# Three block tables instead of two, and each expert block's 128 rows fetched by a plain transfer of the sync engine

## The chip, the cores and the metric

The kernel runs on one core of a Trainium2 chip. The metric is the device time of one execution in microseconds (us). A core has five engines that each run their own instruction stream in order: TensorE (PE in the profile, PEld its weight loads), VectorE (DVE), ScalarE (ACT), GpSimd (POOL) and SyncE (SP, which here only starts transfers). Streams meet at semaphores.

## What is computed

Two transformer layers over x of shape (8, 256, 128), that is 2,048 tokens of 128 numbers, 16 heads of 8:

```python
x = x + attn(layernorm(x))            # layer A: q, k, v, softmax per head, Wout, + residual
x = x + ffn(layernorm(x))             # layer B, below

def ffn(x):                           # rotary attention, then a mixture of experts
    x1 = layernorm(x + attention(x)) * g1 + be1
    p = softmax(x1 @ Wg + bg)                        # 8 experts
    topk_p, topk_i = top_k(p, 2);  topk_p /= sum(topk_p)
    h = gelu(x1 @ W1[e] + b1[e]);  y = h @ W2[e] + b2[e]     # FF = 512
    moe = sum over the two chosen e of share_e * y_e
    return layernorm(x1 + moe) * g2 + be2
```

## The kernel before, in words

**Attention.** 16 tasks (layer and batch) run through a software pipeline. In step s, stage `main` (task s) computes transposed scores, exponentials and values, `mid` (task s + 1) computes row scores only to get each row's maximum, `tail` (task s - 1) finishes the output, and `front`/`load` prepare later tasks. A step has 16 head slots h. In slot h PE runs `main_scores(h)` (L579, two 256-column matmuls) and `mid_scores(h)` (L542, two 256-column matmuls: both query tiles of head h); DVE reduces the 128 x 512 result to two maxima (L1132); ACT takes exponentials (L806); `values` (L601) multiplies them by v; `max_rows` (L561) needs POOL's `split_max` (L1407, L1408). The last steps are TASKS - 3, TASKS - 2 and TASKS - 1 (13 to 15).

**Routing.** Tokens are 16 tiles of 128, in four gate parts (`GATE_TILES`: tiles 0-7, 8-11, 12-13, 14-15). For each part DVE picks the two experts of every token (`gate_first`, `gate_second`, L932 to L955). PE then counts, for each token, how many earlier tokens chose the same expert (`count_spots`): one matmul clears the bank (L403), one matmul per earlier tile and later range adds that tile's counts (`count_others`, L390), one adds the counts inside the tile (L408). DVE turns counts into slot numbers (`gate_index`), and POOL scatters each token's row twice, into the two experts' regions of a DRAM tensor `slots` (`send_rows`, L1279, one indirect transfer per tile and choice).

**Block tables.** The sent rows are worked off in NBLK = 39 blocks of 128 rows of one expert. `block_table` (DVE, L1020 to L1049) writes for each block its expert (`expert_of`) and its row numbers in `slots` (`take`). There are two tables: the first NBA = 17 blocks need tiles 0-11, the other 22 need all tiles.

**Blocks.** POOL's `get_rows(k)` (L1297) gathers block k by an indirect transfer into `xg[k % 8]`. It starts four blocks ahead (AHEAD) and stands in POOL's stream between the `send_y` (L1306, the scatter of a block's results). Block 0 waits until all values are done (`pv_ready`: `xg` lies in the memory of the exponentials), for all rows of tiles 0-11 to have landed (`sent_a`) and for table 1. PE's `block_step(k)` is up(k) (L443 bias, L446, L448), the transpose of block k + 2 (`turn_x`, L430), turn_h(k - 1) (L460) and down(k - 2) (L476, L478, L481).

The last task's tail is interleaved with the first blocks: after block_step(0) comes `count_spots(2)`, after block_step(1) `tail_out`, after block_step(3) `tail_x1` (L638), which needs ACT's `unit_last` (L761), which needs POOL's `rstd_last` (L1312 to L1315), which stands in POOL's stream behind get_rows(8). After block_step(6) comes `count_spots(3)`.

**End.** SP reads the block results back in four quarters (L375); PE sums x1 and the two results (`add_up`, L494 to L497), DVE takes statistics (L1082, L1086), POOL the reciprocal root (`last_rstd`, L1320 to L1323), ACT normalises (L769), DVE multiplies by g2 (L1092), POOL adds x (`last_add`, L1329), SP stores.

## Time and profile before

| what | us |
|---|---|
| median of the runs (493.56 to 496.49) | 496.4 |
| the profiled execution | 495.54 |
| its span, first to last instruction | 493.4 |
| PE busy in the span (85%) | 419.1 |
| DVE, ACT, POOL busy (61%, 62%, 62%) | 302.5, 303.7, 307.5 |
| mean granted TensorE clock, share of full | 0.929 |

A row of the timeline is: start, duration, engine, line, operation, output <- inputs, shapes, count, and in brackets how long the engine sat idle before it and what ended that. Consecutive instructions of one line are merged into one row. A matmul of 4-byte numbers can be two instructions. The 2.1 us between the profiled execution's time and its span lie outside the trace.

### The profile page before, as it was taken

The numbers are of one execution on the slowest core, as the hardware profiler recorded it, in microseconds if no ns is written. First come the engines' busy times: TensorE is split into PE (matmuls) and PEld (weight loads), VectorE is DVE, ScalarE is ACT, GpSimd is POOL, SyncE is SP. The second block draws the span as 40 slices with busy tenths as digits, with TensorE's granted clock in tenths as the row PEclk, the third lists the DMA queues.
The fourth block names the chain that finished last, engine by engine and source line by source line (L and its number), as shares of the span: only waits on it lengthen the run. The fifth ranks groups of instructions, "written<-read, shape, count | busy, mean of one in ns | idle before, by whom it ended". The sixth has DMA issues, their size and how long they took to land. (4 is left out here: it accounts for less than half of the span.)

```text
span 493.4 us, 10981 instructions
## 1 busy us (share of the span) xinstructions
PE 419.1 (85%) x3511; PEld 327.5 (66%) x3511; DVE 302.5 (61%) x784; ACT 303.7 (62%) x682; POOL 307.5 (62%) x466
## 2 busy tenths in 40 slices
PE   2589998999999999999998888539599999999450
PEld 1366776777777777777776656329499898998110
DVE  3587776777777778788779682623266554554140
ACT  4637786787878887878775663411356566665040
POOL 8647535755877965787573663662547777775181
PEclk9999999999999999999999996755799999999785
DMA  4488648757266223222312100010111111111411
GB/s 112 119 256 236 208 155 248 225 137 225 70 182 197 86 66 66 83 49 86 99 54 65 42 23 28 29 43 16 34 34 48 55 51 46 40 54 33 170 43 43
DMA packets 36443, 47.57 MB, mean 96 GB/s; under 512 B 5923, under 2 KB 28962, under 8 KB 36386
## 3 DMA queue, kind: packets, MB, share of 16 engines
q1 hardware_dynamic: 32836, 40.04, 27.8%
q0 software_dynamic: 3552, 6.84, 4.7%
q8 instruction: 30, 0.49, 0.4%
q14 instruction: 25, 0.20, 0.2%
HBM read 24.10 MB, written 23.22 MB: 96 GB/s over the span
## 5 line engine op out<-in xcount | busy, mean ns | idle before, releaser
L1132 DVE TENSOR_REDUCE negmax<-bank 128x2 f32<-128x512 f32 x256 | 169.6, 685 | 65.6 <-PE bank L542 65.2
L806 ACT ACTIVATE probs<-bank 128x512 f32<-128x512 f32 x256 | 144.6, 596 | 36.0 <-PE bank L579 34.6
L579 PE MATMUL bank<-qstack,kstack 128*128 128x256 f32 x512 | 122.7, 323 | 1.4 <-DVE negmax L1132 0.8
L542 PE MATMUL bank<-kstack,qstack 96*128 96x256 f32 x512 | 106.0, 292 | 5.7 <-DVE negmax L1132 3.8
L579 PEld LDWEIGHTS bank<-qstack,kstack 128*128 128x128 f32 x512 | 79.2, 192 | 35.9 <-ACT probs L806 20.1
L542 PEld LDWEIGHTS bank<-kstack,qstack 96*128 96x128 f32 x512 | 80.4, 194 | 9.9 <-issue 3.6
L601 PE MATMUL bank<-probs,vones 128*18 128x256 f32 x1024 | 69.4, 389 | 0.0
L1306 POOL DMA_INDIRECT expert_out<-probs,qk x39 | 38.7, 991 | 23.6 <-DVE probs L1075 15.1
L1297 POOL DMA_INDIRECT probs<-slots,qk x39 | 38.0, 974 | 13.7 <-issue 10.6
L737 ACT ACTIVATE probs<-bank 128x512 f32<-128x512 f32 x39 | 23.3, 598 | 36.1 <-PE bank L448 36.1
L1056 DVE TENSOR_TENSOR kstack<-bank,kstack 128x128 fp32r<-128x128 f32 x39 | 11.3, 291 | 54.4 <-ACT kstack L728 54.4
L791 ACT ACTIVATE qstack<-bank 32x128 fp32r<-32x128 f32 x128 | 34.3, 268 | 12.0 <-PE bank L561 9.8
L601 PEld LDWEIGHTS bank<-probs,vones 128*18 128x18 f32 x1024 | 24.0, 98 | 21.7 <-issue 1.5
L1066 DVE TENSOR_TENSOR kstack<-bank,kstack 128x512 fp32r<-128x512 f32 x39 | 26.9, 691 | 9.1 <-ACT kstack L746 4.9
L1407 POOL TENSOR_SCALAR mt<-negmax 128x16 fp32r<-128x16 f32 x32 | 7.1, 220 | 34.5 <-DVE negmax L1132 33.7
L476 PE MATMUL bank<-w2s,kstack 128*128 x156 | 28.5, 305 | 0.0
L1279 POOL DMA_INDIRECT slots<-rows,index x16 | 16.2, 1015 | 15.0 <-DVE tags L966 10.7
L799 ACT ACTIVATE zT<-bank 128x256 f32<-128x256 f32 x32 | 12.3, 384 | 21.0 <-PE bank L601 21.0
L460 PE MATMUL bank<-ident,probs 128*128 128x128 f32 x156 | 24.8, 284 | 0.0
L1376 POOL TENSOR_TENSOR qk<-qk,rope 128x512 f32<-128x512 f32 x8 | 10.3, 1291 | 22.7 <-DVE qkp L1124 22.7
L746 ACT ACTIVATE kstack<-bank 128x512 fp32r<-128x512 f32 x39 | 23.5, 602 | 1.3 <-PE bank L460 1.2
L481 PE MATMUL bank<-w2s,kstack 128*128 x156 | 23.8, 275 | 0.0
(189 smaller groups left out, 792.4 us busy)
## 6 DMA issues: line engine op xcount, KB each, us to landing
slots<-rows SPq DMA_DIRECT2D x17, 520.0 KB, 4.8
qk_parts<-parts SPq DMA_DIRECT2D x16, 512.0 KB, 2.7
qstack<-qk_parts SPq DMA_DIRECT2D x48, 128.0 KB
kstack<-qk_parts SPq DMA_DIRECT2D x192, 32.0 KB
w_raw<-L_ffn_W SPq DMA_DIRECT2D x16, 256.0 KB, 4.9
w1h<-expert_out SPq DMA_DIRECT2D x4, 512.0 KB, 5.2
out<-probs SPq DMA_DIRECT2D x4, 256.0 KB, 2.3
x<-L_attn_x SPq DMA_DIRECT2D x1, 896.0 KB, 5.1
```

The source lines that it names most:

```text
L460: mm = nc.tensor.transpose(ht_bank[k % 2][:, c * P:c * P + P], hs[k % NX][:, c * P:c * P + P], ident[:])
L476: nc.tensor.matmul(y_bank[k % 2][:, 0:2 * D], hh[k % NX][:, c * P:c * P + P], w2s[:, e, c].rearrange("p a d -> p (a d)"), start=(c == 0), ...
L481: mm = nc.tensor.matmul(y_bank[k % 2][:, 0:D], hl[k % NX][:, c * P:c * P + P], w2s[:, e, c, 0, :], start=False, stop=(c == FC - 1))
L542: mm = nc.tensor.matmul(row_bank(mid, h)[:, i * SEQ:i * SEQ + SEQ], q[0:BIAS_ROW, h // GH, i * P:i * P + P], k[0:BIAS_ROW, h, :], start=Tr ...
L579: mm = nc.tensor.matmul(st_bank[n % 3][:, i * SEQ:i * SEQ + SEQ], kstack[main % 3][:, head, i * P:i * P + P], qstack[main % 3][:, head // ...
L601: mm = nc.tensor.matmul(pv_bank[QUAD * j:QUAD * j + 2 * VCOLS, half * SEQ:half * SEQ + SEQ], vones[t % NV][:, i, GH * half + j, odd * VCOL ...
L791: last = nc.scalar.activation(qstack[t % 3][BIAS_ROW:P, 2 * half + g, i * P:i * P + P], front_bank[at:at + SLOT, 0:P], ACT.Copy)
L806: nc.scalar.activation(probs[:, n % NP].rearrange("p i t -> p (i t)"), st_bank[n % 3][:], ACT.Exp, scale=SCALE).then_inc(exp_done, 1)
L1066: nc.vector.tensor_tensor(hl[k % NX], ht_bank[k % 2][:], hh[k % NX].bitcast(F32), ALU.subtract).then_inc(hl_done, 1)
L1132: nc.vector.tensor_reduce(negmax[mid % 2][:, h, :], row_bank(mid, h)[:].rearrange("p (i t) -> p i t", i=QT), AX.X, ALU.max, negate=True).t ...
L1297: pool.indirect_dma_start(xg[k % NG], None, slots_dram, bass.IndirectOffsetOnAxis(ap=take[:, k:k + 1], axis=0)).then_inc(xg_in[k % NG], 16)
L1306: pool.indirect_dma_start(y_dram, bass.IndirectOffsetOnAxis(ap=give[:, k:k + 1], axis=0), ys[k % NY], None, bounds_check=TOP * TOKENS - 1, ...
```

## The change

**Row fetches.** `get_rows` moves from POOL to SP. For block k SP waits, reads `take[0, k]` (the block's first row number) into a register, and starts a plain transfer of 128 consecutive rows of `slots`. SP runs the 39 in order after its last bias transfer; a slot of `xg` is reused when its block of eight earlier is done.

**Three tables.** PHASES replaces NBA: blocks 0-8 need tiles 0-7, blocks 9-16 tiles 0-11, the rest all tiles.

```diff
-NBA = (TOP * 12 * P - EXPERTS * (P - 1)) // P + 1
+PHASES = ((8, 9), (12, 17), (16, 39))
...
+                def get_rows(k):
...
+                    if k == 0:
+                        sp.wait_ge(pv_ready, GROUPS * TASKS)
+                    for n, (tiles, _) in enumerate(PHASES):
+                        if k == (PHASES[n - 1][1] if n else 0):
+                            sp.wait_ge(sent[n], 16 * TOP * (tiles - (PHASES[n - 1][0] if n else 0)))
+                            sp.wait_ge(table_ready, n + 1)
+                    if k >= NG:
+                        sp.wait_ge(xtr_done, k - NG + 1)
+                        sp.wait_ge(place_done, k - NG + 1)
+                        sp.wait_ge(y_done, k - NG + 1)
+                    row = sp.value_load(take[0:1, k:k + 1], min_val=0, max_val=EXPERTS * REGION + (EXPERTS - 2) * P)
+                    sp.dma_start(xg[k % NG], slots_dram[bass.ds(row, P), :]).then_inc(xg_in[k % NG], 16)
```

Sync engine after the change, from its last transfers of before (the two `bias_parts`) on; `qk` holds the table, `probs` holds `xg`:

```order
L371 DMA kstack<-bias_parts 2x4096
L371 DMA qstack<-bias_parts 2x1024
L387 TENSOR_LOAD qk
L387 ISA x2
L388 ISA
L388 DMA probs<-slots 128x130
L387 TENSOR_LOAD qk
L387 ISA x2
L388 ISA
L388 DMA probs<-slots 128x130
```

The register read, three small instructions and the transfer repeat 39 times; before, the stream went from the bias transfers straight to the read-back of the results.

**Counts.** DVE keeps a running sum over tiles (`earlier`), and `count_spots` is two matmuls.

```diff
+                    for i in range(tiles.start, tiles.stop):
+                        last = nc.vector.tensor_tensor(earlier[:, i + 1], earlier[:, i], sel[:, i], ALU.add)
...
-                    count_others(part, slice(0, tiles.start))
                     pe.wait_ge(picked, part + 1)
-                    count_others(part, tiles)
+                    nc.tensor.matmul(spot[part][:, tiles.start:b], before[:, 1, :], earlier[:, tiles.start:b], start=True, stop=False)
```

TensorE around `count_spots(2)`, before (from the transpose in block_step(0) to block_step(1); `qkp` holds the picks):

```order
L430 MATMUL bank<-ident,probs 128x128
L623 MATMUL bank<-ident,z 128x128 x2
L403 MATMUL bank<-before 128x16
L390 MATMUL bank<-qkp,before 128x16 x12
L390 MATMUL bank<-qkp,before 128x8
L408 MATMUL bank<-qkp,before 128x16
L419 TENSOR_LOAD qk
```

and after (`v_raw` holds `earlier`):

```order
L439 MATMUL bank<-ident,probs 128x128
L632 MATMUL bank<-ident,z 128x128 x2
L419 MATMUL bank<-v_raw,before 128x16
L420 MATMUL bank<-qkp,before 128x16
L428 TENSOR_LOAD qk
```

Thirteen matmuls of `count_others` and the clearing one have become a single matmul, and the wait for the picks now stands ahead of all of them.

**GpSimd's stream.** Without the fetches it shortens; before, from the scatters of tiles 8-11 on (`probs<-slots` are fetches, `expert_out` results):

```order
L1279 DMA slots<-parts,index 17408x130 x3
L1297 DMA probs<-slots,qk 128x130 x6
L1279 DMA slots<-rows,index 17408x130 x2
L1279 DMA slots<-probs,index 17408x130 x2
L1297 DMA probs<-slots,qk 128x130 x2
L1306 DMA expert_out<-probs,qk 4096x128
L1297 DMA probs<-slots,qk 128x130
L1312 TENSOR_SCALAR rstd<-mv 128x2
```

and after:

```order
L1303 DMA slots<-parts,index 17408x130 x3
L1303 DMA slots<-rows,index 17408x130 x2
L1303 DMA slots<-probs,index 17408x130 x2
L1312 DMA expert_out<-probs,qk 4096x128
L1318 TENSOR_SCALAR rstd<-mv 128x2
```

All nine fetches ahead of `rstd_last` are gone, three of them behind the scatters of tiles 12-13. The scatters of tiles 0-7 are also spread anew over the last three steps: ahead of `split_max(1)` in step 14 stand two scatters where five stood.

```diff
                     if s == TASKS - 2:
-                        send_rows(0, 4, 8)
+                        send_rows(0, 2, 6)
                     if s == TASKS - 1:
-                        send_rows(1, 5, 8)
+                        send_rows(1, 2, 8)
...
                     if s == TASKS - 2:
-                        send_rows(1, 0, 5)
+                        send_rows(1, 0, 2)
```

On DVE, step 15 runs `block_table(0)` in slot 1, ahead of `gate_first(1)`, where two `last_base` stood; PE's `count_spots(1)` moves from slot 6 to 4; `gate_shares` and `gate_alt` of part 1 go ahead of `tail_z`; `block_table(1)` stands in slot 9, and a third one follows `gate_index(3)`.

**Row scores.** `mid_scores(h)` is one 512-column matmul: query tile h % 2 against both heads of a pair, instead of both tiles against one head.

```diff
-                        for i in range(QT):
-                            mm = nc.tensor.matmul(row_bank(mid, h)[:, i * SEQ:i * SEQ + SEQ], q[0:BIAS_ROW, h // GH, i * P:i * P + P],
-                                                  k[0:BIAS_ROW, h, :], start=True, stop=True)
+                        nc.tensor.matmul(row_bank(mid, h)[:], q[0:BIAS_ROW, h // GH, i * P:i * P + P],
+                                         k[0:BIAS_ROW, two:two + 2, :], start=True, stop=True).then_inc(s_ready, 1)
```

**End.** The first quarter's sum is two DVE additions in place of PE's three matmuls, and the addition of x moves from POOL (`last_add`) to DVE, behind the product with g2:

```diff
+                    if q == 0:
...
+                        link(nc.vector.tensor_tensor(to, y_rows[:, 0:BT, 0], y_rows[:, 0:BT, 1], ALU.add))
+                        link(nc.vector.tensor_tensor(to, to, rows[:, 0:BT, 0:D], ALU.add))
...
+                    nc.vector.tensor_tensor(xf[q], xf[q], x[:, q * BT:q * BT + BT, :], ALU.add).then_inc(y_out_ready, 1)
```

## Rows read from the trace of the kernel before

**Rows 1.** The page: the span, and PE's busy tenths in 40 slices.

```profile
span 493.4 us, 10981 instructions
...
PE   2589998999999999999998888539599999999450
```

**Rows 2.** Timeline of TensorE in a steady attention step, two head pairs of matmuls.

```profile
151.30 0.40 PE L542 MATMUL bank<-kstack,qstack 96*128 96x256 f32 x2
151.54 0.40 PE L579 MATMUL bank<-qstack,kstack 128*128 128x256 f32 x2
```

**Rows 3.** Groups by line and shape: `mid_scores`, count, busy and mean, idle before and releasers.

```profile
L542 PE MATMUL bank<-kstack,qstack 96*128 96x256 f32 x512 | 106.0, 292 | 5.7 <-DVE negmax L1132 3.8 <-DMA kstack<-qk_parts 1.6
```

**Rows 4.** Timeline of VectorE in the last attention step.

```profile
293.17 1.28 DVE L989 TENSOR_TENSOR x<-x,be_all 128x512 f32<-128x512 f32 x2
...
297.34 0.19 DVE L955 TENSOR_TENSOR qkp<-qkp 128x32 f32<-128x32 f32 x1
...
310.38 0.13 DVE L1020 COPY totals<-bank 128x8 f32<-128x8 f32 x1
...
314.22 0.15 DVE L1049 TENSOR_SCALAR used_rows<-used 128x1 f32<-128x1 f32 x1
```

**Rows 5.** Timeline of TensorE in the last attention step.

```profile
297.86 0.65 PE L561 MATMUL bank<-ident,mt 128*32 128x128 f32 x8 [3.28 <-POOL mt L1408]
...
300.88 1.91 PE L601 MATMUL bank<-probs,vones 128*18 128x256 f32 x16
...
303.84 2.83 PE L390 MATMUL bank<-qkp,before 128*128 128x40 f32 x24
...
315.49 1.06 PE L601 MATMUL bank<-probs,vones 128*18 128x256 f32 x16
```

**Rows 6.** Timeline of GpSimd, then TensorE: the first fetch and the first block.

```profile
325.47 0.99 POOL L1297 DMA_INDIRECT probs<-slots,qk  x1 [2.09 <-issue]
...
328.05 0.47 PE L430 MATMUL bank<-ident,probs 128*128 128x128 f32 x1 [11.50 <-DMA probs<-slots,qk]
```

**Rows 7.** DMA issues from 300 us on: KB each, median us from issue to landing.

```profile
out<-probs SPq DMA_DIRECT2D x4, 256.0 KB, 2.3
probs<-slots,qk POOLq DMA_INDIRECT x39, 2.5
```

**Rows 8.** Timeline of TensorE: `count_others` of part 2.

```profile
333.20 5.70 PE L390 MATMUL bank<-qkp,before 128*128 128x16 f32 x26
```

**Rows 9.** Timeline of GpSimd, then TensorE: `rstd_last` and the matmul that waits for it.

```profile
351.71 0.21 POOL L1312 TENSOR_SCALAR rstd<-mv 128x2 f32<-128x2 f32 x1
...
354.22 0.69 PE L638 MATMUL bank<-ident,res 128*128 128x128 f32 x2 [5.38 <-ACT res L761]
```

**Rows 10.** Timeline of TensorE and VectorE: counts of part 3 and the last pick.

```profile
364.71 3.72 PE L390 MATMUL bank<-qkp,before 128*128 128x24 f32 x32
...
366.42 0.17 DVE L955 TENSOR_TENSOR qkp<-qkp 128x16 f32<-128x16 f32 x1
```

**Rows 11.** Timeline of TensorE: the first W1 matmul of blocks 8, 15, 22 and 38.

```profile
372.91 0.39 PE L446 MATMUL bank<-w1h,kstack 128*128 x1
...
391.44 0.39 PE L446 MATMUL bank<-w1h,kstack 128*128 x1
...
408.99 0.39 PE L446 MATMUL bank<-w1h,kstack 128*128 x1
...
450.38 0.39 PE L446 MATMUL bank<-w1h,kstack 128*128 x1
```

**Rows 12.** Timeline of the end: last sum, last statistics, last root, last addition.

```profile
473.95 1.02 PE L497 MATMUL bank<-w1h,ident 128*128 128x512 f32 x2
...
476.71 0.38 DVE L1086 BATCH_NORM_AGGREGATE mv<-bn 128x2 f32<-128x6 f32 x4
...
478.20 0.19 POOL L1320 TENSOR_SCALAR rstd<-mv 128x4 f32<-128x4 f32 x1
...
482.79 1.26 POOL L1329 TENSOR_TENSOR probs<-probs,x 128x512 f32<-128x512 f32 x1 [1.14 <-DVE probs L1092]
```

More of the change, by code:

```diff
@@ L153, in build @@
         fill_set, filled = sem("fill_set"), sem("filled")
-        sent_a, sent_b, shares_ready = sem("sent_a"), sem("sent_b"), sem("shares_ready")
+        sent = [sem(f"sent{i}") for i in range(len(PHASES))]
+        shares_ready = sem("shares_ready")
         b_split, b_out, b_in, ones_set = (sem(n) for n in ("b_split", "b_out", "b_in", "ones_set"))
@@ L383, in _ @@
                 pe.wait_ge(consts_in, 16)
-                def count_others(part, tiles):
-                    for i in range(tiles.start, tiles.stop):
-                        a, b = max(i + 1, GATE_TILES[part].start), COUNT_TO[part]
-                        if a < b:
-                            nc.tensor.matmul(spot[part][:, a:b], before[:, 1, :], sel[:, i].unsqueeze(1).broadcast_to([P, b - a, EXPERTS]),
-                                             start=False, stop=False)
                 def count_spots(part):
@@ L715, in _ @@
                     block_step(k)
-                for q in range(QUARTERS):
+                for q in range(1, QUARTERS):
                     add_up(q)
@@ L768, in unit @@
                         n = q * BT + i
-                        last = nc.scalar.activation(xf[q][:, i, :], sum_bank[q][:, i * D:i * D + D], ACT.Identity,
+                        last = nc.scalar.activation(xf[q][:, i, :], sums[q][:, i * D:i * D + D], ACT.Identity,
                                                     scale=rstd2[:, 0, n:n + 1], bias=rstd2[:, 1, n:n + 1])
@@ L1200, in _ @@
                             if h == 0: gate_scores(1)
-                            if h == 1:
-                                for q in range(QUARTERS // 2):
-                                    last_base(q)
+                            if h == 1: block_table(0)
                             if h == 2:
@@ L1215, in _ @@
                                 nc.vector.memset(ones_rows[0:2].bitcast(F32), 1.0).then_inc(ones_set, 1)
+                                for q in range(QUARTERS // 2):
+                                    last_base(q)
                             if h == 12: x1_rows(tail)
@@ L1482, in _ @@
                         send_rows(1, 8, 12)
-                for k in range(AHEAD):
-                    get_rows(k)
                 for k in range(NBLK + 3):
-                    get_rows(k + AHEAD)
                     if k == 1:
```

124 lines of the change are left out of this document (57 added, 67 removed).

## The prediction

> **What bounds the kernel now.** I read the page's slices first: PE is over 90% busy through the steady attention steps and again through the blocks, and half idle or worse in slices 26, 27 and 29 (308 to 333 us, 345 to 358 us) and from slice 38 on [rows 1]. So the two long stages are PE's, and a change that only relieves other engines can gain little there. The gain must come from the seam between them, from 293 to 373 us, and from the end, after 455 us. The chain of waits and the timelines then say what the holes in the seam wait for.
>
> The seam has five costs. In step 15 PE stands 3.28 us for POOL's row maxima, which wait behind scatters in POOL's stream [rows 5]. In the same step it spends 2.83 us on counting [rows 5]. The last values end at 315.49 + 1.06 = 316.55, and the first block's transpose starts at 328.05, after 11.50 us of idle PE: POOL must first finish its scatters of tiles 8-11, see them land (2.09 us) and issue a fetch (325.47, 0.99) [rows 5, 6]. Counting for tiles 12-13 takes 5.70 us [rows 8]. Then PE waits 5.38 us for the normalisation of the last attention rows, which began only at 351.71 because POOL was busy with fetches [rows 9].
>
> In the blocks the step is 2.507 us where PE does not wait (391.44 to 408.99, seven steps), but 77.47 us from block 8 to block 38, 30 steps, is 2.582 each [rows 11]. POOL is why: each block costs it a fetch and a scatter, both about 0.99 busy plus 0.30 to the next, together near 2.58. PE falls back by that much and waits for rows now and then.
>
> **The change part by part.** The profiled execution is 495.54 us: its span of 493.4 and 2.1 outside it. It lies 0.9 under the median of 496.4.
>
> *Row scores.* A pair of 256-column matmuls takes 0.24 us (151.30 to 151.54) [rows 2]. At 2.4 GHz 512 columns are 0.213 us, so joining them saves between 0 and 0.027 us each, 0 to 6.9 us over 256. I take 0.005 each, 1.3 us, because the step's waits on ACT and DVE stay. Against it, head 0 now waits for the columns of two heads: all such waits were 1.6 us [rows 3], and I charge 0.5. Sum: 0.8 saved, with bounds of 1.6 lost and 6.9 gained.
>
> *Last attention step.* The 3.28 us wait mostly goes, since two scatters instead of five stand ahead. But it does not become a gain: DVE is late next. It now runs a whole block table before the second gate part. The table of before takes 310.38 to 314.37, 4.0 us for 17 operations [rows 4]; one operation more makes 4.2. Before, the picks ended at 297.53, with 1.28 us of `last_base` and 0.30 of waiting in between [rows 4]. So the picks end at 297.53 - 1.58 + 4.2, plus four running sums of about 0.22 each, that is 301.05. In step 13 eight more running sums (1.7 us) delay DVE, while PE counts less and POOL has two scatters fewer; I carry 0.9 of delay: 302. PE waits for this in slot 4, counts in 0.4, and has the rest of its step before it: from 300.88 to 316.55 is 15.67, less 3.05 for the old counting [rows 5], 12.6. The values end at 302.4 + 12.6 = 315.0, against 316.55.
>
> *First block.* Tiles 0-7 are then long sent, and SP waits only for the values. What follows is the register read and the transfer. A transfer of SP lands 2.3 us after its issue (256 KB), an indirect fetch 2.5 [rows 7]; with 65 KB here I take 2.3. The read and its small instructions have no row on SP. PE does the same read once a block and its step still is 2.507 us [rows 11], so the bounds are 0 and 2.5; I take 0.5, near the low end, because PE's step shows no gap for it. With 0.2 for semaphores, block 0 starts at 318.0 instead of 328.05: **10.0 us gained** (8 to 10.5).
>
> The Trainium skill (DMA: Bandwidth & Descriptors, section on latency and other measured facts) states a floor of about 600 ns for such a register load. By it the sum would be 0.1 us smaller, an estimate, if one read is on the path; no run here shows it yet.
>
> *From the first block to the last attention row.* Before, 328.05 to 354.22, 26.2 us. The 5.70 us of counting [rows 8] become two short matmuls, but PE now waits for DVE's picks, about 1.7 us after it arrives; that leaves 4.0. On POOL three fetches of 0.99 + 0.30 between the scatters and the root disappear [rows 6, 9], 3.8 more, as POOL is what the root waits for. **7.8 us gained**; with the first part alone it is 4.0.
>
> *Counts of tiles 14-15.* 3.72 us of matmuls [rows 10], but the last pick comes at 366.59, 1.9 us after they begin, and two running sums follow (0.4) and 0.4 of counting: the count ends at 367.4 instead of about 368.5. **1.1 gained.**
>
> *Blocks.* POOL keeps one transfer of 1.28 us per block and is no longer near the limit. SP has one read and one issue per step and may run eight blocks ahead. So the step goes to PE's 2.507: 77.47 - 30 x 2.507 = **2.2 gained**. Blocks 9 and 17 wait for tables 2 and 3 and their scatters; these are finished several steps ahead of PE, which by the step time reaches block 9 some 28 us after block 0, so they cost nothing. Had they no cover, the landing of a scatter, 2 us, would show.
>
> *End.* Four additions of 1.26 leave POOL, of which the last lies wholly on the path, and DVE pays 0.64 for one of that size (1.28 for two) [rows 4, 12]. From the last sum (474.97) to the last addition (484.05) it took 9.08. Of this POOL was 1.1 late (statistics at 477.09, root begun at 478.20) and the last addition costs 0.6 less [rows 12]: 7.4 remain. The last of three sums comes earlier than the last of four, but the second quarter's rows land later than the first's; I take 1.1. **2.8 gained**, between 0.6 and the 5.0 of four whole additions.
>
> Sum: 0.8 + 10.0 + 7.8 + 1.1 + 2.2 + 2.8 = 24.7. 495.54 - 24.7 = **470.8 us**.
>
> **The rivals.**
>
> *The first block is no earlier.* If the read and first transfer take as long as POOL's fetch did, or something else holds the first block, the 10.0 us are lost and 14.7 stay: 480.8. For it: the landing of 2.3 us is measured on other transfers. Against it: 8.9 of the 11.50 us of idle are scatters and their landing, on which block 0 no longer depends [rows 6].
>
> *Every block pays for its register read.* The kernel reads one number at a time. If this is not run ahead but lies in each block, 39 x 0.5 = 19.5 us come back and the time is 490.3. For it: the read waits for a done block, and the transfer waits for the read. Against it: that block is eight earlier, four steps or 10 us of lead even for the transpose two blocks ahead. The Trainium skill (same page and section) says of these loads that compilers unroll them fourfold to spread their floor of 600 ns, which speaks against reading singly; by that floor 39 reads would be 23.4 us and the time 494.2, an estimate.
>
> *SP becomes the bound, slower than before.* If read, issue and waiting on SP exceed the step, each block takes SP's time p: the cost is 38 x (p - 2.507). From p = 3.16 us the whole 24.7 are gone, and at 3.4 the time is about 505. For it: nothing shows a register-addressed transfer of SP. Against it: SP's transfers were issued with 0.35 to 0.4 us each, so the read would have to take over 2.7, more than the step in which PE hides its own.
>
> **How the numbers follow.** The forecast, 462 to 476, has 0.66: below it are the extremes of the row scores (+5.6), the end (+2.2) and the read (+0.5). The first rival with milder forms of it (step 15 longer by some us, only one half of the 7.8) gives 476 to 482: 0.14. Below 462: 0.07. The second rival, 482 to 500: 0.08, half of it within 1% of before. Slower: 0.05. The range is 462 to 482 and leaves 0.20 out. One per cent, about 5 us, is what a measurement of this kernel can tell from no change. Faster: 0.66 + 0.14 + 0.07 + 0.04 = 0.91; same 0.04; slower 0.05.
>
> **What would show it.** Right: the first transpose of a block at about 318, with its idle before it near 3 us; `tail_x1` about 18 us later; blocks 8 to 38 in 75 to 76 us; no PE wait for rows there; last addition about 7.4 us after the last sum. PE should show a new wait in step 15, released by the running sums. Wrong: PE waits on rows in many blocks (second rival), an SP period over 2.5 us (third), or an attention step that changes by more than 0.4 us, as the row scores then weigh more than I gave them. What could upset it most is DVE: it takes over work in steps 13 and 15 and at the end, and each operation there is linked to the next.

## The result, and the profile after

The changed kernel takes 469.25 us (median of four, 468.37 to 470.04) against 495.39 for the kernel before, timed beside it: a ratio of 0.9475, with a 95% interval of 0.9434 to 0.9517. The profiled execution is 470.04 us with a span of 468.2, where the one before was 495.54 with 493.4. The forecast was 470.8. The sum came out within 2 us, but its terms did not: about 5.7 us too much was expected along the way, and 6.1 us came at a place that the sum had left out. One execution of the kernel before, of 780.01 us in a later session, was in the slow state, and no median here counts it.

Seven points cut both spans into stages. All are read from timelines: the first logits matmul of the second layer, the end of the last values, the first transpose of a block, `tail_x1` of the last attention step, the start of the last counting matmul, the end of the last sum, and the end of the last addition. The last column is what the prediction said of each stage.

| stage, us | before | after | difference | predicted |
|---|---|---|---|---|
| start to first logits of layer 2 | 201.66 | 201.71 | +0.05 | -0.8 |
| to the end of the values | 114.89 | 116.05 | +1.16 | -1.55 |
| to the first transpose of a block | 11.50 | 3.48 | -8.02 | -8.5 |
| to `tail_x1` | 26.17 | 18.34 | -7.83 | -7.8 |
| to the last counting matmul | 14.06 | 12.86 | -1.20 | -1.1 |
| to the end of the last sum | 106.69 | 104.32 | -2.37 | -3.3 |
| to the end of the last addition | 9.08 | 8.23 | -0.85 | -1.7 |
| to the end of the span | 9.35 | 3.21 | -6.14 | 0 |
| span | 493.4 | 468.2 | -25.2 | -24.7 |

The page of the changed kernel, answering to [rows 1], with PE's granted clock in tenths of full speed below it:

```profile
span 468.2 us, 10479 instructions
...
PE   2488999999999999999999779585788999999480
...
PEclk9999999999999999999999979987888999999866
```

The seam is shorter, but slices 23 and 24 (257 to 281 us) read 7, where the slices of that time read 8 before: an attention step ahead of the seam has become worse.

**The seam.** TensorE's timeline, answering to [rows 5, 6, 8, 9] (start, duration, engine, line, operation, then in brackets the idle time ahead and what ended it):

```profile
304.85 0.62 PE L419 MATMUL bank<-v_raw,before 128*128 128x40 f32 x2 [5.03 <-DVE v_raw L970]
...
316.70 1.06 PE L610 MATMUL bank<-probs,vones 128*18 128x256 f32 x16
321.24 0.48 PE L439 MATMUL bank<-ident,probs 128*128 128x128 f32 x1 [3.48 <-DMA probs<-slots]
...
327.47 0.39 PE L419 MATMUL bank<-v_raw,before 128*128 128x16 f32 x2 [1.33 <-DVE v_raw L970]
...
339.58 0.69 PE L647 MATMUL bank<-ident,res 128*128 128x128 f32 x2 [2.60 <-ACT res L770]
...
352.22 0.37 PE L419 MATMUL bank<-v_raw,before 128*128 128x24 f32 x2 [2.48 <-DVE v_raw L970]
```

The 3.28 us for POOL's row maxima are gone. In their place PE waits 5.03 us for VectorE's running sums, as forecast. The 11.50 us ahead of the first block are 3.48, and `tail_x1` waits 2.60 instead of 5.38.

**The fetches.** SP's own instructions by line, answering to [rows 7]: each block's read of the row number and its transfer (minimum, median and maximum in ns, then first and last start):

```profile
L387 SPq TENSOR_LOAD <-qk x39: 262/267/466, 317.8 to 421.4; - x39
L387 SPq FUSED_REGOPS  x39: 152/152/181, 318.3 to 421.7; - x39
...
L388 SPq DMA_DIRECT2D probs<-slots x39: 337/338/384, 318.8 to 422.2; - x39
...
DMA to landing us min/median/max: 1.7/1.8/2.6
```

From the end of the values (317.76) to the first issue (318.77) the read costs 1.0 us, and the landing follows. For the blocks, `up` of block 8 and of block 38, answering to [rows 11]:

```profile
357.42 0.40 PE L455 MATMUL bank<-w1h,kstack 128*128 x1
...
433.11 0.39 PE L455 MATMUL bank<-w1h,kstack 128*128 x1
```

That is 75.69 us for 30 steps, 77.47 before, and PE waits nowhere in them for rows.

**The end.** Timelines of TensorE, VectorE and GpSimd, answering to [rows 12], then the closing instructions of the program by line (L295 is the block that holds all engines; `DRAIN` is the last thing an engine does before the common end):

```profile
455.74 1.02 PE L506 MATMUL bank<-w1h,ident 128*128 128x512 f32 x2
461.80 0.20 POOL L1329 TENSOR_TENSOR rstd<-rstd 128x4 f32<-128x4 f32 x1
464.30 0.69 DVE L1116 TENSOR_TENSOR probs<-probs,x 128x512 f32<-128x512 f32 x1
...
L295 POOLq DRAIN  x1: 6208/6208/6208, 461.8 to 461.8; - x1
...
L295 SPq DRAIN  x1: 7/7/7, 467.5 to 467.5; - x1
```

and the same closing rows of the kernel before, where the block is line 292:

```profile
L292 POOLq DRAIN  x1: 10455/10455/10455, 482.8 to 482.8; - x1
...
L292 SPq DRAIN  x1: 7/7/7, 486.6 to 486.6; - x1
```

Here lies what the prediction left out. Before the change SP has its last store landed and is through at 486.6, but the program ends at 493.4, when POOL's drain is over: 482.8 + 10.455 = 493.3, that is 9.2 us after POOL's last addition (484.05). After the change POOL's last operation ends at 462.00 and the drain at 468.0, 6.0 us later, 0.5 after SP. POOL issued 110 indirect transfers before (32 scatters, 39 fetches, 39 results) and 71 now.

### The profile page after: what moved, and what is told of

Read it like the earlier page. It is cut to its first block, busy times and chain, and to the rows that moved or that the text cites. A ratio compares the mean times of both kernels' runs of the same rounds, so it can differ in the third digit from the quotient of the medians.

```text
span 468.2 us, 10479 instructions
## 1 busy us (share of the span) xinstructions
PE 401.1 (86%) x3153; PEld 290.2 (62%) x3153; DVE 312.9 (67%) x831; ACT 303.4 (65%) x682; POOL 264.5 (56%) x423
## 4 chain that ended last, share of the span: by engine, by line
PE 55%; POOL 14%; DVE 12%; issue 6%; DMA 5%; SPq 4%; ACT 2%; POOLq 0%; ACTq 0%; DVEq 0%
PE bank L588 10%; PE bank L610 8%; PE bank L552 8%; PE bank L455 4%; DVE negmax L1157 3%; PE bank L485 3%; PE bank L469 3%; PE bank L490 3%; PE bank L530 3%; PE bank L452 2%; PE bank L570 2%; PE bank L457 2%; PE bank L626 1%; POOL parts L1387 1%; DMA qk_parts<-parts 1%
## 5 line engine op out<-in xcount | busy, mean ns | idle before, releaser
L552 PE MATMUL bank<-kstack,qstack 96*128 96x512 f32 x256 | 105.3, 417 | 9.1 <-DVE negmax L1157 5.5
L588 PEld LDWEIGHTS bank<-qstack,kstack 128*128 128x128 f32 x512 | 83.4, 193 | 38.6 <-ACT probs L815 20.1
L552 PEld LDWEIGHTS bank<-kstack,qstack 96*128 96x128 f32 x256 | 49.7, 195 | 13.9 <-issue 7.8
L764 ACT ACTIVATE probs<-bank,probs 128x128 f32<-128x128 f32 x39 | 14.3, 368 | 11.5 <-PE bank L490 11.5
```

The source lines that it names most:

```text
L552: nc.tensor.matmul(row_bank(mid, h)[:], q[0:BIAS_ROW, h // GH, i * P:i * P + P], k[0:BIAS_ROW, two:two + 2, :], start=True, stop=True).the ...
L588: mm = nc.tensor.matmul(st_bank[n % 3][:, i * SEQ:i * SEQ + SEQ], kstack[main % 3][:, head, i * P:i * P + P], qstack[main % 3][:, head // ...
```

## The experiments

The theory after this reading: fetching on SP gains at four places (first block, `tail_x1`, blocks, and a shorter drain); the attention steps lost what step 13 lost; and the end gained through POOL's drain. The rivals stand with each run. All runs start from the changed kernel. The first logits of the second layer come at 202.4 to 206.5 us in these runs, against 201.7 in the two profiles above. In all of them PE's granted clock is half for some 3 to 10 us of the first 100 us, and in the two profiles above nowhere there. The kernel before is 1 to 4 us longer in the same sessions too (medians of 496.56, 499.56 and 498.54). The sessions ran on different chips, so the chip is not ruled out as the reason. So ratios are to the kernel before of the same session, and stages are compared from that first logits matmul on.

| run | median us | ratio (95%) | logits to values end | to first transpose | to `tail_x1` | to last count | to last sum | to last addition | to end |
|---|---|---|---|---|---|---|---|---|---|
| changed kernel | 469.25 | 0.9475 (0.9434-0.9517) | 116.05 | 3.48 | 18.34 | 12.86 | 104.32 | 8.23 | 3.21 |
| fetches on POOL | 489.59 | 0.9860 (0.9805-0.9915) | 115.62 | 10.40 | 22.15 | 13.40 | 107.88 | 7.13 | 6.42 |
| blocks 17-38 on POOL | 472.20 | 0.9454 (0.9385-0.9523) | 115.71 | 3.17 | 18.25 | 11.61 | 104.22 | 8.24 | 4.97 |
| end as before | 473.83 | 0.9502 (0.9422-0.9582) | 116.17 | 3.09 | 18.43 | 11.63 | 104.56 | 8.55 | 6.24 |
| last roots on ACT | 470.86 | 0.9433 (0.9402-0.9463) | 115.35 | 3.41 | 19.66 | 13.01 | 104.33 | 6.00 | 2.75 |
| part 0 counted by PE | 469.52 | 0.9468 (0.9411-0.9524) | 111.69 | 3.35 | 18.34 | 12.88 | 104.35 | 8.25 | 3.18 |
| first table later | 467.56 | 0.9432 (0.9383-0.9480) | 113.38 | 2.93 | 18.25 | 11.58 | 104.33 | 8.27 | 3.22 |
| both of these | 468.03 | 0.9442 (0.9368-0.9515) | 110.01 | 3.26 | 18.23 | 14.82 | 104.39 | 8.24 | 3.19 |
| scatters as before | 472.69 | 0.9458 (0.9420-0.9497) | 116.14 | 3.31 | 17.84 | 13.18 | 104.86 | 7.46 | 3.26 |
| two tables | 476.83 | 0.9575 (0.9542-0.9608) | 111.46 | 11.98 | 17.83 | 13.23 | 104.67 | 7.66 | 3.24 |
| three reads | 472.93 | 0.9460 (0.9397-0.9522) | 116.09 | 4.07 | 19.40 | 11.59 | 104.53 | 8.18 | 3.22 |
| scores by head | 472.47 | 0.9428 (0.9343-0.9513) | 116.08 | 3.23 | 18.34 | 12.95 | 104.58 | 8.28 | 3.24 |
| table later, roots on ACT | 467.42 | 0.9357 (0.9325-0.9389) | 113.66 | 3.12 | 18.81 | 15.81 | 104.31 | 6.07 | 2.73 |

**Fetches back on POOL.**

```diff
-                    row = sp.value_load(take[0:1, k:k + 1], ...)
-                    sp.dma_start(xg[k % NG], slots_dram[bass.ds(row, P), :]).then_inc(xg_in[k % NG], 16)
+                    pool.indirect_dma_start(xg[k % NG], None, slots_dram, bass.IndirectOffsetOnAxis(ap=take[:, k:k + 1], axis=0)
+                                            ).then_inc(xg_in[k % NG], 16)
...
+                for k in range(AHEAD):
+                    get_rows(k)
```

> The changed kernel with the 39 fetches put back on POOL as indirect transfers, four ahead, as before; three tables, order and end stay. Theory (the place of the fetches is what brought the first block forward): POOL's last scatter of tiles 8 to 11 ends at 325.2 in the changed kernel, so the first fetch lands near 328 and the first transpose stands at about 328 instead of 321.2 (+6.8); from there to tail_x1 POOL's fetches stand ahead of rstd1 again, 22 to 26 us instead of 18.3 (+4 to +8); blocks 8 to 38 take 77.5 instead of 75.7 (+1.8). Sum +12 to +16: 481 to 486 us. Rival (the third table did it, the engine that fetches does not matter): first transpose within 2 us of 321, total 469 to 473.

Measured 489.59 us, four more than the upper expectation; three of them are the later start. TensorE's timeline and the closing row:

```profile
331.12 0.47 PE L419 MATMUL bank<-ident,probs 128*128 128x128 f32 x1 [10.40 <-DMA probs<-slots,qk]
...
353.27 0.69 PE L627 MATMUL bank<-ident,res 128*128 128x128 f32 x2 [5.09 <-ACT res L750]
```

```profile
L295 POOLq DRAIN  x1: 9742/9742/9742, 478.1 to 478.1; - x1
```

The wait ahead of the first block is back at 10.40 (+6.9) and the one of `tail_x1` at 5.09 (stage +3.8). From block 8 to block 38 it takes 78.09 us (371.80 to 449.89), +2.4. And a part came that was not in the expectation: the span ends 6.42 us after the last addition instead of 3.21. POOL's last operation ends at 478.69, and the drain at 478.1 + 9.742 = 487.8, 9.15 us later, as in the kernel before, which also had 110 indirect transfers. The rival, that the third table alone brought the first block forward, falls. One thing is moved together here: POOL's first fetch starts at 328.49, right behind its last scatter of tiles 8-11. No run puts fetches on POOL ahead of these scatters, so whether the engine or the place in POOL's stream counts is not separated.

**Blocks 17 to 38 fetched by POOL**, as a dose between the two: 93 indirect transfers.

```diff
-                for k in range(NBLK):
+                for k in range(PHASES[1][1]):
                     get_rows(k)
```

with the indirect `get_rows` of before on POOL for the rest, under semaphores of their own.

> The changed kernel with blocks 17 to 38 (22 of 39) fetched by POOL through indirect transfers, blocks 0 to 16 by SP as now. Theory D: POOL then issues 93 indirect transfers instead of 71, its closing drain is 0.084 x 22 = 1.8 us longer (7.8 after its last operation instead of 6.0); first block near 321 as now; blocks 8 to 38 lose up to 1.7 us again since POOL pays a fetch and a scatter per block there. Sum +1.8 to +3.5: 471 to 473 us. Rival (the drain does not count transfers): 6.0 us after POOL's last operation, +0 to +1.7. The first block alone carries the gain of the move in either case: first transpose and tail_x1 as in the changed kernel, within 1 us.

```profile
L296 POOLq DRAIN  x1: 8005/8005/8005, 462.3 to 462.3; - x1
```

POOL's last operation ends at 462.54, the drain at 470.3: 7.8 us, as expected. The three counts lie on a line: 71 give 6.0, 93 give 7.8, 110 give 9.2, which is 0.08 us for each indirect transfer. The blocks cost nothing here: block 8 to 38 takes 75.71 us, so from block 17 on POOL's fetch and scatter per block stay hidden. (The stage from `tail_x1` to the last count is 1.3 us shorter here, and in the next run, because PE's clock stayed full there; see "Both edits".) The first block and `tail_x1` stand as in the changed kernel, so SP is needed for the early fetches and for the drain, not for the pace of the late blocks.

**The end as before.**

```diff
-        sums = (first_sum, banks[6], banks[0], banks[1])
+        sums = (banks[7], banks[6], banks[0], banks[1])
...
-                    nc.vector.tensor_tensor(xf[q], xf[q], x[:, q * BT:q * BT + BT, :], ALU.add).then_inc(y_out_ready, 1)
...
+                    nc.gpsimd.tensor_tensor(xf[q], xf[q], x[:, q * BT:q * BT + BT, :], ALU.add).then_inc(y_out_ready, 1)
```

> The changed kernel with the end as before: PE sums the first quarter too, and the four additions of x go back to POOL. Theory D (POOL's closing drain decides the end: it runs from POOL's last operation and takes about 0.084 us for each indirect transfer POOL issued; 9.2 us after the last addition with 110 of them before, 6.0 us with 71 after): with 71 transfers and POOL's last operation being the last addition again, the span ends 6.0 to 6.2 us after that addition instead of 3.2; read-back issue to last addition returns from 23.1 to about 24.9. Sum +4.5 to +5: 473 to 475 us. Rival (the prediction's own account: the additions and the first sum are all that the end changed, 1.8 as the traces show them): 470.5 to 471.5, and the span ends about 3.2 us after the last addition, or 9.3 as before the change.

```profile
L295 POOLq DRAIN  x1: 7270/7270/7270, 463.6 to 463.6; - x1
```

The last addition on POOL ends at 464.86 and the drain at 470.9: 6.0 us, for 71 transfers again. So the span ends 6.24 us after the last addition, not 3.21 and not 9.35. In the stages the old end costs 3.6 us (0.24 + 0.32 + 3.03), a little less than expected; the additions alone, the prediction's account, are 0.3 of it. This splits the 6.14 us of the closing stage: 3.2 come from 39 transfers fewer, as with the fetches on POOL (6.42 against 3.21), and 3.0 from POOL's work ending ahead of the last addition.

**The last roots off POOL.** ScalarE takes the square root (and one more on a scratch value ahead of the quarters), VectorE the reciprocal; POOL ends with its last scatter.

```diff
-                for q in range(QUARTERS):
-                    last_rstd(q)
...
+                    nc.scalar.activation(rstd2[:, 0, tiles], rstd2[:, 0, tiles], ACT.Sqrt).then_inc(root_done, 1)
...
+                    link(nc.vector.reciprocal(rstd2[:, 0, tiles], rstd2[:, 0, tiles]))
```

> The changed kernel with the inverse roots of the last norm taken from POOL: ScalarE takes the square root, VectorE its reciprocal and the product with the mean, so POOL does nothing after its last scatter of results (issued at 439.66 in the changed kernel). Theory D (POOL's closing drain, 6.0 to 6.2 us with 71 indirect transfers, runs from POOL's last operation and sets the end): the drain now ends near 447, far ahead of the end; the span ends with the last store, about 2.5 to 2.7 us after the last addition instead of 3.2, and that addition comes 1 to 2 us earlier since POOL's 2.6 us for the last root become about 1. Sum -1.5 to -2.5: 467 us. Rival (the drain waits for something else than POOL's own work): the span ends 3.2 us or more after the last addition still.

```profile
L296 POOLq DRAIN  x1: 7258/7258/7258, 443.2 to 443.2; - x1
...
L296 SPq DRAIN  x1: 7/7/7, 469.2 to 469.2; - x1
```

The drain is through at 450.5 and no longer matters: the span ends 2.75 us after the last addition, with SP. The last sum is 6.00 us from that addition instead of 8.23. That is 2.7 us over both stages. The median does not show them (470.86; the ratio's interval overlaps the changed kernel's), as `tail_x1` came 1.3 later and the start 3.2. Ahead of that `tail_x1` PE's granted clock is half from 323.1 to 336.8 here, and in the changed kernel from 319.1 to 325.9 and 329.3 to 332.7.

**Part 0 counted by PE**, to test step 13. PE's count of part 0 is one matmul per tile again, and the running sums of tiles 0-7 and `gate_shares(0)` go behind `gate_index(0)`.

```diff
...
-                            if h == 8: gate_shares(0)
                             if h == 9: gate_index(0)
+                            if h == 12:
+                                gate_shares(0)
+                                dve.wait_ge(picked, 1)
+                                link(add_before(0))
```

> The changed kernel with part 0 (tiles 0 to 7) counted by PE as before, its running sums and gate_shares(0) behind gate_index(0) at head 12 of the third-last step. Theory (the DVE work put ahead of index 0, 1.57 us of running sums and 0.72 us of shares, made max_rows late, and PE's waits there the half clock behind): index is ready near 269.5 instead of 272.2, no stretch at half clock from 272 to 278, logits matmul of that step near 274 instead of 279.0, half to all of it carried through the next steps: 464 to 466 us. Rival A (it is absorbed in the last step by the counts of part 1): logits matmul early as said, but the end of the values at 317 to 318 still and 468.5 to 469.5 us. Rival B (the half clock has another cause): index early, half clock stays, gain under 2.7 us.

TensorE's and VectorE's rows of step 13 in the changed kernel (first the running sums and the index on VectorE, then the row maxima that wait for it, a values group and the logits):

```profile
265.69 1.57 DVE L970 TENSOR_TENSOR v_raw<-v_raw,qkp 128x8 f32<-128x8 f32 x8
...
271.42 0.78 DVE L1025 CAST index<-spots 128x8 int32<-128x8 f32 x2
```

```profile
272.25 0.66 PE L570 MATMUL bank<-ident,mt 128*32 128x128 f32 x8 [1.40 <-DVE index L1025]
...
274.85 1.91 PE L610 MATMUL bank<-probs,vones 128*18 128x256 f32 x16
...
278.96 0.61 PE L655 MATMUL bank<-wg_sb,x1t 128*128 128x8 f32 x4 [0.19 <-ACT x1t L859]
```

and in this run:

```profile
273.26 0.43 PE L577 MATMUL bank<-ident,mt 128*32 128x128 f32 x8 [0.56 <-DVE index L1041]
...
278.39 0.51 PE L662 MATMUL bank<-wg_sb,x1t 128*128 128x8 f32 x4
```

Step 13, from one logits matmul to the next, takes 20.02 us before, 25.26 after, and 21.38 here (257.01 to 278.39). The granted clock between 274 and 278 us is 0.50 in the changed kernel, half of 2.4 GHz. It fell at 271.3, in the third of three waits in quick succession (1.35, 1.55 and 1.40 us), and rose at 278.1; here it is 1.00 from 270 to 282. The runs agree: all that keep the running sums ahead of the index have 3 us or more at half clock between 270 and 284, and neither run with part 0 counted by PE has any. The theory holds, and the gain is carried: the values end 4.4 us earlier after the first logits. The median stays at 469.52 mainly because the run started 3.4 us later. This is one case in which only the stages tell what an edit does.

**The first table later**, to test step 15.

```diff
...
-                            if h == 1: block_table(0)
...
-                            if h == 5: gate_index(1)
+                            if h == 5:
+                                gate_index(1)
+                                block_table(0)
```

> The changed kernel with block_table(0) moved from head 1 of the last attention step to behind gate_index(1) (the totals of part 0 in a tile of their own). Theory (the 4 us of the first table stand ahead of the picks of part 1, and PE waits 5.03 us for their running sums): the picks begin near 297.3 instead of 301.2, PE's wait for the running sums falls from 5.0 to 1 to 1.5 us, the values end 3 to 4 us earlier (near 314), the table is ready before them; 465 to 466.5 us. Rival (another wait takes its place: POOL's scatters, or ScalarE's exponentials): the wait is gone but the values end at 316.5 to 318, 468 to 469.5 us.

```profile
303.38 0.39 PE L419 MATMUL bank<-v_raw,before 128*128 128x40 f32 x2 [2.35 <-DVE v_raw L970]
...
313.88 0.44 PE L647 MATMUL bank<-ident,res 128*128 128x128 f32 x2 [2.17 <-POOL res L1349]
```

The wait falls from 5.03 to 2.35 us and the stage to the end of the values by 2.7, less than the 3 to 4 expected: in part the rival is right, since a new wait of 2.17 us for POOL's normalisation stands at `tail_x1` of this step. Step 15 is 18.03 us instead of 20.42. In it PE's clock stays full between 300 and 312 us, where the changed kernel has half clock from 302.0 to 308.8, so part of the gain may be the clock's. From the first logits on the run is 4.5 us shorter, but 1.3 of this lie between `tail_x1` and the last count, where the edit does nothing (next run).

**Both edits.** The two diffs above together.

> The two edits together (part 0 counted by PE with its shares at head 12; the first table behind gate_index(1)). Theory: they lie one behind the other on the path, so their gains add: 460 to 463 us. Rival (both feed the same late chain, DVE's work for part 1): no more than the larger of the two, 464 to 466 us.

The values end 6.0 us earlier than in the changed kernel, of 7.0 that the two gains make, so most of both stands as far as there. But the median is 468.03, and the stage from `tail_x1` to the last count takes 14.82 us instead of 12.86 (and 11.58 with the later table alone). PE's clock in that stage, in windows of this run (length, busy time and count of PE, PEld, DVE, ACT and POOL, then granted clock, DMA share, GB/s):

```profile
336.00:340.00 4.00, 4.00 (x22) 3.78 (x21) 2.70 (x7) 2.48 (x7) 1.07 (x1) 0.63 0.12 33
340.00:344.00 4.00, 4.00 (x17) 3.51 (x17) 1.23 (x7) 1.37 (x4) 0.98 (x1) 0.52 0.14 37
```

PE is busy throughout, at little over half clock, after its 2.63 us wait at `tail_x1`. In four other runs with a wait of 2.61 to 2.63 us there (first table later, end as before, blocks 17-38 on POOL, three reads) the clock stayed full behind it and the stage took 11.6 us. The changed kernel itself lies between, with 0.63 in the second of these windows:

```profile
340.00:344.00 4.00, 3.91 (x19) 3.15 (x18) 2.44 (x9) 2.73 (x8) 1.07 (x1) 0.63 0.07 17
```

Its half clock lasts from 339.6 to 343.0, and the stage takes 12.86; the runs with part 0 by PE, roots on ACT and scores by head have the same there, with 12.9 to 13.0. Which of these happens differs from run to run; what decides it stays open. So a difference of 1 to 3 us in this stage is not put down to an edit here. The start, 1.8 us later, is the rest of what the median hides.

**Scatters of tiles 0-7 as before.**

```diff
                     if s == TASKS - 2:
-                        send_rows(0, 2, 6)
+                        send_rows(0, 4, 8)
...
-                        send_rows(1, 0, 2)
+                        send_rows(1, 0, 5)
```

> The changed kernel with the scatters of tiles 0 to 7 spread over the steps as before (five ahead of split_max(1) in the last but one step). Theory (in the last attention step VectorE's chain to the running sums of part 1 is the path; POOL's scatters are not): the 3.3 us wait of max_rows for POOL comes back, PE's wait for the running sums shrinks from 5.0 to about 1.8, and the values end within 0.7 us of the changed kernel's; total 468.5 to 471 us. Rival (the spread is a gain of its own): the values end 2.5 to 3.3 us later, 472 to 473 us.

```profile
306.19 0.42 PE L570 MATMUL bank<-ident,mt 128*32 128x128 f32 x8 [3.06 <-POOL mt L1408]
...
309.66 0.62 PE L419 MATMUL bank<-v_raw,before 128*128 128x40 f32 x2 [1.78 <-DVE v_raw L970]
```

POOL's wait is back with 3.06, the wait for the running sums shrinks to 1.78, where 1.8 was expected, and the values end at the same place (116.14 against 116.05). The median of 472.69 lies above the expectation with a start that is 4.7 us later. The new spread of the scatters gains nothing where VectorE's chain is the path.

**Two tables.** The first table is written behind `gate_index(1)` again.

```diff
-PHASES = ((8, 9), (12, 17), (16, 39))
+PHASES = ((12, 17), (16, 39))
```

> The changed kernel with two tables as before (blocks 0 to 16 need tiles 0 to 11, the rest all), the fetches still plain transfers of SP. Theory (the third table is what lets SP start the first block at the end of the values): SP must wait for the scatters of tiles 8 to 11, the last of which ends on POOL at 325.2 in the changed kernel; 2.1 to land, 1.0 for SP's read, 2.4 to land again: first transpose at 330 to 331 instead of 321.2; tail_x1 then follows in about 16.5 instead of 18.3 since POOL and the counts are ahead of it. Sum +6 to +8: 475 to 477 us. Rival (only the engine of the fetches mattered): first transpose within 2 us of 321, 469 to 471 us.

```profile
326.87 0.48 PE L439 MATMUL bank<-ident,probs 128*128 128x128 f32 x1 [11.98 <-DMA probs<-slots]
```

The wait ahead of the first block is 11.98 us, longer than before the change. It came at 326.87 and not at 330: without a table ahead of the picks the values end 4.6 us earlier, and the scatters too. So the third table saves 8.5 us of waiting. Of the 4.6, it costs 3.5 in step 15 (20.42 against 16.96); the other 1.1 stand in step 13 (25.26 against 24.11), where half clock lasts 3.4 us here and 6.8 in the changed kernel. From the first logits to the end of the span the run with two tables is 3.6 us longer. The rival, that only the engine matters, falls: in these runs the first block's wait is gone only with both, the move to SP and the third table.

**Three reads per block.**

```diff
+                    for _ in range(READS):
+                        sp.value_load(take[0:1, k:k + 1], ...)
                     row = sp.value_load(take[0:1, k:k + 1], ...)
```

> The changed kernel with three register reads per block on SP instead of one (the same number, read again). One read and its small instructions took 0.45 to 0.5 us in the changed kernel's rows (0.267 + 0.152 + 0.018). Theory (reads run ahead of PE, only the first is on the path): first transpose 0.9 us later, blocks 8 to 38 still 75 to 76 us, SP about 1.9 us per block; total 469.5 to 471 us. Rival (every block pays for its reads): 39 x 0.9 = 35 us more, 500 to 505 us.

SP's first transfers, merged, in this run:

```profile
321.82 7.10 SPq L391 DMA_DIRECT2D probs<-slots  x4
```

The first issue comes 2.1 us after the values (319.71) instead of 1.0, so a read costs 0.55 us on the path. The stage to the first transpose grows by only 0.6, as that transfer landed sooner. SP needs (7.10 - 0.34) / 3 = 2.25 us per block, still under PE's step, and block 8 to 38 takes 75.73 us (359.75 to 435.48): none of these blocks pays. The first ones do: the transpose of block 1 waits 1.71 us for its rows where it waited 0.78 for VectorE. `tail_x1` comes 1.06 later after the first transpose, with half clock up to 335.3.

**Row scores by head.**

```diff
-                        nc.tensor.matmul(row_bank(mid, h)[:], q[0:BIAS_ROW, h // GH, i * P:i * P + P],
-                                         k[0:BIAS_ROW, two:two + 2, :], start=True, stop=True).then_inc(s_ready, 1)
+                        for i in range(QT):
+                            mm = nc.tensor.matmul(row_bank(mid, h)[:, i * SEQ:i * SEQ + SEQ], q[0:BIAS_ROW, h // GH, i * P:i * P + P],
+                                                  k[0:BIAS_ROW, h, :], start=True, stop=True)
```

> The changed kernel with the row scores as before: two 256-column matmuls per head, one head at a time. Theory (the merged matmuls gain 0.1 us per steady step, and the wait for two heads' stacks costs about 1.1 us at the start, net near 0): steady steps back from 16.41 to 16.5 us, the first logits matmul of the second layer within 0.5 us of the changed kernel's, total 468 to 471 us. Rival A (the merging carries part of the gain, up to the 6.9 us of the prediction's bound): 472 to 476 us. Rival B (the wait for two heads costs): 466 to 468 us.

A step of the first layer, from the transposes of `xn` to the next ones, takes (188.18 - 122.13) / 4 = 16.51 us here and (185.57 - 119.92) / 4 = 16.41 in the changed kernel; before the change it was 16.51. A step of the second layer is 17.35 in both. The third set of these transposes comes at 23.40 here and 24.91 there. Against the kernel before, the changed kernel is 1.49 us late at that set (23.42), 1.07 two steps on (52.53 against 51.46), and makes up about 0.1 per step until it is level at 202.7. So the merged matmuls save 0.1 us per step of one layer, and the wait for two heads takes it back at the start; the median, 472.47, is above the expectation by a start that is 2.7 us later, so the point of the first logits could not be compared. The group of the changed kernel by line, answering to [rows 3]:

```profile
L552 PE MATMUL bank<-kstack,qstack 96*128 96x512 f32 x256 | 105.3, 417 | 9.1 <-DVE negmax L1157 5.5 <-DMA kstack<-qk_parts 3.2
```

3.2 us wait for stacks where 1.6 did.

**The first table later, and the last roots on ACT.** The fastest that these runs point to.

> The edit before together with the first block table behind gate_index(1) (own totals for part 0). If both gains stand apart (table 1.7 us in the medians and about 4.5 in the stages after the start; root 1.5 to 2.5): 464 to 466 us, the fastest of all. Rival (the seam's half clock takes the table's gain back, as it did with two edits there): 466.5 to 468 us.

467.42 us, within the rival's range, but with a ratio of 0.9357 and an interval of 0.9325 to 0.9389, which lies wholly below the changed kernel's 0.9434 to 0.9517: about 1.2% faster, though the two were timed in different sessions, and the run with the later table alone (467.56, interval 0.9383 to 0.9480) is not told apart from it. In the profiled execution, the longest of the four, half clock after `tail_x1` took back 3 us, as the rival has it (15.81 against 12.86); the four times spread from 465.29 to 470.80.

## Why the prediction came out, point by point

**Row scores** (0.8, bounds -1.6 to 6.9). Measured: nothing net at the first logits of the second layer (+0.05). The direction of both parts was right. The wait for two heads cost 1.1 us as carried into the steady steps, where 0.5 was charged, and the steps won back 1.0 and not 1.3.

**Last attention step: the failed step.** "In step 13 eight more running sums (1.7 us) delay DVE, while PE counts less and POOL has two scatters fewer; I carry 0.9 of delay." The delay carried into step 15 was 3.8 (logits of step 14 at 295.74, 291.98 before). The running sums (1.57) were sized rightly, but `gate_shares`, moved ahead of the index, adds 0.7, and the two casts to the index take 0.78 instead of 0.26: the second ends at 272.20, beside a GpSimd operation (L1419) that ends at 272.17. So the index is 2.7 late, and PE's waits came with half clock until 278. The prediction counted the first of these costs alone, and no clock. The run with part 0 counted by PE gives 3.9 of step 13's 5.2 back. Step 14 is 1.4 us shorter than before, which leaves the 3.8. The rest of the term holds: with 3.8 in place of 0.9 the values would end at 317.9, and they end at 317.76. The new wait stood where it was forecast, behind the picks, and the removed POOL wait was indeed worth nothing.

**First block** (10.0). Measured 6.8 in absolute time. 2.8 of the difference is the term above; the fetch itself is 3.48 instead of 3.0, since the read costs 1.0 up to the issue and not 0.7, and from the issue to the transpose it takes 2.47 and not 2.3. The Trainium skill (DMA: Bandwidth & Descriptors, section on latency and other measured facts) states some 600 ns for such a load, and the 0.55 per additional read agrees with it; a load's own row is 0.267.

**First block to `tail_x1`** (7.8): 7.83. The fetches on POOL account for 3.8 of it, as the first run shows; the other 4.0 are left for the counts, as forecast, but no run puts the counting matmuls back. **Counts of tiles 14-15** (1.1): 1.2, with 4.0 us at half clock in this stage before and 3.4 after; at full clock throughout, as in four of the runs, the changed stage takes 11.6.

**Blocks** (2.2): 1.8 from block 8 to 38, and no wait for rows; the step from block 8 to 9 takes 3.09 us, the others about 2.5. Before, PE waited for rows twice on this way, 0.44 us at 386.9 and 0.91 at 413.3. The rival in which every block pays falls by the run with three reads. That POOL's pace was the cause holds only in part: with blocks 17 to 38 on POOL nothing is lost.

**End** (2.8). By its own account it was 1.8: 0.85 from the last sum to the last addition instead of 1.7, and 0.94 from the read-back's issue to the last sum (15.77 to 14.83) instead of 1.1. What was missed is the stage behind it: 9.35 us from the last addition to the end of the span, taken as fixed. It was POOL's drain, and it fell by 6.14. Nothing in the argument spoke of it, though the row of L292 was in the trace.

So the total was near by luck: 3.6 us too hopeful over the attention steps, 0.5, 0.9 and 0.85 at the fetch, the blocks with the sums, and the last quarter, against 6.1 not seen at the end.

## What to carry to other kernels

Follow the chain to the end of the span, not to the last useful operation: an engine that issues many indirect transfers may have a closing drain that lasts microseconds, and then both its number of transfers and the moment of its last small operation count. When a step is moved on an engine that stands ahead of TensorE, price the work put in front of the one result that TensorE waits for, and add the slower clock that may follow its waits. Where runs start differently, compare stages from a common point, and look at the granted clock in each; medians hid gains of 2.7 us (roots on ACT) and 4.4 us (part 0 counted by PE) here.

## What was not expected of the hardware

POOL's closing drain lasts 6.0 us with 71 indirect transfers issued, 7.8 with 93 and 9.2 with 110, wherever POOL's last operation lies (with 71: 6.0 after 462.00 in the changed kernel, 6.0 after 464.86 with the old end, 5.95 after 444.51 with the roots on ACT). The transfers added were all fetches of one size, so whether their number or their bytes count is open.

Two small POOL operations took three times as long beside VectorE's last multiplications. GpSimd's rows of the third and fourth quarter's root, and VectorE's beside the latter:

```profile
455.62 0.19 POOL L1326 TENSOR_SCALAR rstd<-mv 128x4 f32<-128x4 f32 x1 [0.56 <-DVE mv L1109]
455.87 0.19 POOL L1327 TENSOR_SCALAR rstd<-mv 128x4 f32<-128x4 f32 x1
...
459.36 0.54 POOL L1326 TENSOR_SCALAR rstd<-mv 128x4 f32<-128x4 f32 x1 [1.91 <-DVE mv L1109]
459.96 0.66 POOL L1327 TENSOR_SCALAR rstd<-mv 128x4 f32<-128x4 f32 x1
```

```profile
459.19 0.66 DVE L1115 TENSOR_TENSOR probs<-probs,g_all 128x512 f32<-128x512 f32 x1
459.88 0.69 DVE L1116 TENSOR_TENSOR probs<-probs,x 128x512 f32<-128x512 f32 x1
```

Each POOL operation ends as a VectorE one does (459.90 and 459.85, 460.62 and 460.57), and 0.8 us of the end go there. The Trainium skill (GPSIMD Engine Reference, section on specifications) says that POOL and VectorE share their way to SBUF and collide where a VectorE instruction has two SBUF inputs; both rows here have two, and the trace agrees. A GpSimd operation that had begun before such a row was not lengthened: L1328 at 456.15 took 1.02 us beside the row that began at 456.63. In the run with the fetches on POOL only one of the last operations is caught so (0.55 instead of 0.20), and the last addition comes 7.13 us after the last sum, not 8.23. The rest of that difference is VectorE's: its last statistics begin 1.21 us after the last sum in the changed kernel, behind the two operations of an earlier quarter, and 0.58 after it there. With the additions moved to VectorE this is part of why the last addition came only 0.85 us nearer to the last sum.
